# Gathered-expert MLP: six of eight second-table inner products as GpSimd products summed by ScalarE

## The edit

Of the eight inner products with the rows of the second table, DVE keeps heads 6 and 7. For heads 0 to 5 GpSimd multiplies `hg` with the gathered row, in place in GB, and ACT copies the product onto itself with its accumulator on, which writes the sum into `lin`. GpSimd's loop is turned so that the products of tile t come after the gathers of gathB for tile t and of gathA for tile t + 1; the order of the gathers among themselves stays. On ACT the six sums stand ahead of the `hgT` copy. On DVE the `yield`s that stood between the inner products stand together behind the two that are left, followed by the wait for ACT's last sum.

```diff
             NT = 32
+            SHARED = 6
...
# dve_peer
-                    for h in range(8):
+                    for h in range(SHARED, 8):
                         dve.wait_ge(*PR.act.has("hg", t))
                         dve.wait_ge(*GAT[1][h].has(t))
-                        if h > 1:
+                        if h > SHARED + 1:
                             dve.wait_ge(*PR.dve.has("lin2", t, h - 2))
                         dve.tensor_tensor_reduce(out=(hacc, jk)[h % 2][:, :], in0=hg[:, :], in1=GB[:, h, 0:512], scale=1.0,
                                                  scalar=0.0, op0=ALU.mult, op1=ALU.add, accum_out=lin[:, 8 + h:9 + h]).then_inc(
                             *PR.dve.tick("lin2", t, h))
-                        if h % 2:
-                            yield
+                    for _ in range(4):
+                        yield
                     dve.wait_ge(*PR.dve.has("lin2", t, 7))
+                    dve.wait_ge(*PR.act.has("lin2", t, SHARED - 1))
                     dve.tensor_tensor(lin[:, 8:16], lin[:, 8:16], gt_[:, :], ALU.mult).then_inc(*PR.dve.tick("lout", t))
# act_peer
                     act.wait_ge(*PR.dve.has("lin2", t - 1, 7))
+                    act.wait_ge(*PR.pool.has("prod", t - 1, SHARED - 1))
                     act.wait_ge(*PR.dve.has("hacc", t, 7))
                     act.activation(hg[:, :], hacc[:, :], ACT.Gelu).then_inc(*PR.act.tick("hg", t))
...
+                    for h in range(SHARED):
+                        act.wait_ge(*PR.dve.has("lout", t - 1))
+                        act.wait_ge(*PR.pool.has("prod", t, h))
+                        act.activation(GB[:, h, 0:512], GB[:, h, 0:512], ACT.Copy, accum_out=lin[:, 8 + h:9 + h]).then_inc(
+                            *PR.act.tick("lin2", t, h))
                     act.wait_ge(*PR.pe.has("out", t - 1))
                     act.wait_ge(*PR.pe.has("hgT", t))
                     act.activation(hgT[:, :], psk.tile("hgT", t)[:, :], ACT.Copy).then_inc(*psk.emptied(PR.act, "hgT", t))
# pool
+                pool.wait_ge(*PR.dve.has("idx", 0))
+                for h in range(8):
+                    gather(pool, 0, 0, h)
                 for t in range(NT):
-                    pool.wait_ge(*PR.dve.has("idx", t))
-                    for h in range(8):
-                        if t:
-                            pool.wait_ge(*(PR.dve.has("hacc", t - 1, h) if h else PR.dve.has("hid", t - 1)))
-                        gather(pool, 0, t, h)
                     for h in range(8):
                         pool.wait_ge(*PR.dve.has("oacc", t - 1, h))
                         gather(pool, 1, t, h)
+                    if t + 1 < NT:
+                        pool.wait_ge(*PR.dve.has("idx", t + 1))
+                        for h in range(8):
+                            pool.wait_ge(*(PR.dve.has("hacc", t, h) if h else PR.dve.has("hid", t)))
+                            gather(pool, 0, t + 1, h)
+                    for h in range(SHARED):
+                        pool.wait_ge(*PR.act.has("hg", t))
+                        pool.wait_ge(*GAT[1][h].has(t))
+                        pool.tensor_tensor(GB[:, h, 0:512], hg[:, :], GB[:, h, 0:512], ALU.mult).then_inc(
+                            *PR.pool.tick("prod", t, h))
```

## The computation

```python
def _L1_ffn_ref(x, Wq, keys, W_in, W_out, in_a, in_b, out_a, out_b):
    # x: [4096 tokens, 256]; 8 heads, top 1 of 128x128 key pairs each
    ...
    A_in, B_in = in_a[indices], in_b[indices]      # 256 and 512 wide
    A_out, B_out = out_a[indices], out_b[indices]  # 512 and 256 wide
    gate = relu(scores)
    hidden = x @ W_in.T                            # 512 wide
    lin = einsum('bnd,bnhkd->bnhk', x, A_in) * gate
    hidden = hidden + einsum('bnhk,bnhkd->bnd', lin, B_in)
    hidden = gelu(hidden)
    out = hidden @ W_out.T
    lout = einsum('bnd,bnhkd->bnhk', hidden, A_out) * gate   # the inner products changed here
    return out + einsum('bnhk,bnhkd->bnd', lout, B_out)
```

## Baseline

| | |
|---|---|
| median of 3 runs | 4627.91 us (4625.25 to 4630.49) |
| profiled execution | 4623.66 us, span 4621.9 us |
| busy, share of the span | PE 83%, DVE 56%, ACT 35%, POOL 21% |
| busy in a stretch of layer 1, 1650 to 1900 us of the span (250 us) | DVE 215.95 us, PE 176.42 us, POOL 115.23 us, ACT 57.74 us |

### Profiler output for the unedited kernel

The page is one execution under the profiler, slowest core; times in us unless marked ns, Lnnn a source line. Parts: engine busy times, 40 slices in busy tenths (PEclk is TensorE's granted clock), DMA queues, the critical chain, the costliest instruction groups (busy, mean ns, idle before and its releaser), DMA issues.

```text
span 4621.9 us, 47802 instructions
## 1 busy us (share of the span) xinstructions
PE 3835.5 (83%) x17684; PEld 2090.3 (45%) x17684; DVE 2610.5 (56%) x6011; ACT 1612.1 (35%) x2238; POOL 988.3 (21%) x884
## 2 busy tenths in 40 slices
PE   8899997586776667677789999998788888888888
PEld 6577774253332333233356666665233333333332
DVE  4434334548998888888732322325645755665571
ACT  2333332232222222221222322222155555455557
POOL 1511111405444444444312222220000000000000
PEclk7899998788888888888789999998799999999999
DMA  4455550116555455455400000000000000000000
GB/s 147 149 200 200 201 198 23 51 65 181 170 167 158 146 162 165 152 158 158 157 12 1 0 1 0 1 4 16 0 1 1 1 1 5 10 5 1 1 1 19
DMA packets 96153, 356.63 MB, mean 77 GB/s; under 512 B 15440, under 2 KB 42720, under 8 KB 85936
## 3 DMA queue, kind: packets, MB, share of 16 engines
q0 software_dynamic: 57328, 301.90, 20.3%
q1 hardware_dynamic: 37504, 49.58, 3.2%
q10 hardware_dynamic: 1088, 2.10, 0.1%
HBM read 322.32 MB, written 31.20 MB: 76 GB/s over the span
## 4 chain that ended last, share of the span: by engine, by line
PE 58%; DVE 27%; ACT 8%; issue 5%; POOL 0%; DMA 0%; DVEq 0%; POOLq 0%; ACTq 0%; SPq 0%
PE ps L171 47%; DVE pm L2221 7%; PE ps L2044 5%; PE ps L1663 2%; ACT P L2356 2%; DVE mi L1351 2%; DVE oacc L1421 2%; DVE hacc L1392 2%; DVE tm L1281 1%; DVE mx L1347 1%; PE ps L1704 1%; DVE hacc L1408 1%; DVE jk L1408 1%; PE ps L536 1%; DVE QS L2209 0%
## 5 line engine op out<-in xcount | busy, mean ns | idle before, releaser
L2221 DVE TENSOR_REDUCE pm<-ps 128x2 f32<-128x1024 f32 (+3 forms) x640 | 658.5, 1062 | 251.3 <-PE ps L171 248.1
L2356 ACT ACTIVATE P<-ps 128x1024 f32<-128x1024 f32 (+3 forms) x640 | 561.9, 899 | 391.0 <-PE ps L171 389.7
L1534 POOL DMA_INDIRECT gathB<-in_tab,idx x256 | 289.4, 1130 | 557.5 <-DVE oacc L1421 506.9
L171 PE MATMUL ps<-QS,KS 64*128 64x512 f32 (+3 forms) x1280 | 270.7, 433 | 79.3 <-DVE pm L2221 63.9
L171 PE MATMUL ps<-KS,QS 64*128 64x512 f32 (+3 forms) x1280 | 288.1, 452 | 53.2 <-DVE pm L2221 38.1
L1534 POOL DMA_INDIRECT gathA<-in_tab,idx x256 | 285.0, 1113 | 217.0 <-DVE gte L1365 115.9
L2044 PE MATMUL ps<-P,Va 128*32 128x512 f32 (+3 forms) x2560 | 309.5, 551 | 3.2 <-ACT P L2356 2.4
L171 PE MATMUL ps<-f,K 128*128 128x512 f32 x1024 | 264.5, 412 | 7.4 <-POOL f L1851 5.4
L171 PEld LDWEIGHTS ps<-KS,QS 64*128 64x128 f32 x1280 | 122.3, 189 | 289.0 <-DVE pm L2221 109.4
L171 PE MATMUL ps<-WS,xn 128*128 128x512 f32 x512 | 247.5, 624 | 0.0
L171 PEld LDWEIGHTS ps<-f,K 128*128 128x128 f32 x1024 | 201.2, 197 | 63.7 <-POOL f L1851 8.2
(11 more groups left out here) (361 smaller groups left out, 7078.9 us busy)
## 6 DMA issues: line engine op xcount, KB each, us to landing
xs_sorted<-zero SPq DMA_DIRECT2D x1, 9088.0 KB, 33.3
xs<-xs_sorted SPq DMA_DIRECT2D x71, 128.0 KB, 3.1
ys_sorted<-ys SPq DMA_DIRECT2D x71, 128.0 KB, 1.8
gathA<-in_tab,idx POOLq DMA_INDIRECT x256, 5.3
gathB<-in_tab,idx POOLq DMA_INDIRECT x256, 5.0
out<-xT SPq DMA_DIRECT2D x8, 512.0 KB, 3.1
xT<-in_x SPq DMA_DIRECT2D x4, 512.0 KB, 9.1
xT<-in_x ACTq DMA_DIRECT2D x4, 512.0 KB, 8.8
```

What stands on the lines that cost most here:

```text
L171: m = pe.matmul(out, w, x, start=start and i == 0, stop=stop and i == len(pairs) - 1, skip_group_check=True)
L1534: pool.indirect_dma_start(out=(GA, GB)[half][:, h, :], out_offset=None, in_=d[f"tab{half}"], in_offset=bass.IndirectOffsetOnAxis(ap=idx[t ...
L2221: dve.tensor_reduce(pm[:, 2 * pr:2 * pr + 2, qt, c], pairs.tile("s", j, pr, qt, c)[:, :, 0:w], AX.X, ALU.max).then_inc(*pairs.emptied(PP.d ...
L2356: act.activation(P_[:, :, off:BW], pairs.tile("s2", j, n, kt, pr)[:, :, off:BW], ACT.Exp).then_inc(*pairs.emptied(MN.act, "s2", j, n, kt, pr))
```

## Forecast, written ahead of the run

DVE, fullest engine in layer 1 (216 of 250 us), was taken to bound it: 3.7 us per tile saved, 1.9 lost to ACT's standing still, about 1.8 left, 57 us over 32 tiles; 4628 - 57 = 4571 us, between 4520 and 4632.

## Measured

About level: a run takes 0.31% more time than it did.

| | before | after |
|---|---|---|
| median, 24 runs each | 4626.46 us (4620.62 to 4639.12) | 4640.51 us (4630.83 to 4655.82) |
| ratio to before | | 1.0031, 95% interval 1.0025 to 1.0037 |
| span of the profiled execution | 4621.9 us | 4638.7 us |
| busy over the span: DVE, ACT, POOL | 2610.5, 1612.1, 988.3 us | 2595.7, 1732.6, 1224.3 us |

The kernel became slower by 0.31%, some 14 us, where 57 us less had been forecast. DVE lost 192 inner products, and still its busy time fell by only 14.8 us.

A forecast was written before the change was run, and what follows sets the result against it.

The forecast's parts named there:

- six inner products fewer save 118 us: DVE in layer 1: about 0.62 us each, 3.7 us per tile, 118 us over 32 tiles, if nothing else binds.
- six fit behind the gathers: GpSimd in layer 1: six products of 1.27 us behind sixteen gathers of 22.5 us, with gaps some 8.5 us.
- taken alone: GpSimd's loop per tile: with products, last sum and first oacc step 32.6 us, hidden under a DVE period of 35.0 us.
- ACT's standing still and the longer loop: Layer 1: ACT waits for the products, delaying the hgT copy and DVE's mamba step; estimated at 1.9 us per tile.
- The way to the other side: Layer 1 slower: products about 2 us each, mamba step late, loop past 39 us, about 4645 us; slower by over 0.2%: 0.12.
- The late mamba step: DVE in layer 1, slower case: mamba step served only after ACT's sums; with stretched products the loop passes 39 us.

## Looking back

### Why the forecast gain did not come

**The main cause.** The products that moved to GpSimd hold up the engine that they were taken from. While GpSimd streams a product (two tensors read from SBUF, one written), a DVE operation on tensors that all lie in SBUF stands still. In the trace of the kernel after, five groups of unchanged DVE operations grew by 102 us: the conv step of the mamba branch (a scaled tensor of 128x512 added to another) from 752 to 1293 ns in the mean, with the longest at 8304 ns; a cast of 16 columns from 172 to 916 ns. Against this stand the 118 us of inner products taken away, 192 times 0.615 us. With GpSimd kept about as long by small gathers instead, and every wait left as it was, the large operations were back at their old durations, the cast at 223 ns, and the kernel took 4595.2 us against 4640.5. With the products there and ACT's sums left out it took 4619.3 us, and with small gathers in the place of those products 4541.3 us. So the streaming costs 45 us beside ACT's waits and 78 us without the sums on ACT. It is not the only cost, but the one that turns the gain into a loss: without it the change would have been 31 us faster than before.

The Trainium skill, "SBUF — State Buffer", section "SBUF: two separate sides", says that DVE and GpSimd share a pair of SBUF ports as an exclusive lock, taken by DVE operations in a two-port mode or with two SBUF inputs, and that the one that starts first has it for its whole instruction while the other blocks. The trace agrees on which operations are held: the conv step and `u` times `tm` (both of the mamba branch, two SBUF inputs) and the cast and the scaling by a constant column (one input) were held, and the maxima from PSUM and the operations with one PSUM input were not; that the one-input operations ran in a two-port mode is not shown. On two points it shows something else. DVE was held not for the 1.27 us of one product but, in 22 of 23 cases, until the whole run of six was over (a cast that began 2.15 us into the run ended 0.03 us behind it). And the start that the trace records did not decide: eight of these 22, seven conv steps and one scaling, are recorded as starting 0.17 to 0.57 us before the run, and were held to its end all the same.

Step by step, what the prediction said:

- *DVE sets the pace of layer 1, and six inner products fewer save 118 us.* Right: with them gone and nothing put elsewhere DVE's busy time in layer 1 fell by 118.8 us, its idle time grew by 8.0, and the kernel was 109 us faster (99 to 118).
- *A product takes 1.27 us on GpSimd, and six fit behind the gathers.* The duration was right (1269 ns), and they did fit: ahead of the next gathB gather GpSimd still waited 4.3 to 21.1 us for DVE in every tile. From this it was concluded that, "taken alone", the products hide. This is the step that failed. It asked only whether GpSimd had the time, and not what DVE is doing in these 7.4 us. The cost of the products to DVE has no term in the sum; it measured 45 us as the last thing added, and 103 us in DVE's busy time.
- *ACT's standing still and the longer loop cost 1.9 us per tile, 61 us.* The mechanism was right and the size some 17 us too small: with small gathers for products the kernel was 31 us faster than before instead of 109, so these waits cost 78 us, 2.4 us per tile. Alone the sums cost 27 us and the occupation of GpSimd 25 us; together they cost more than the two added up (78 against 52 us; by the lengths of layer 1, 77 against 62). The waits say why: ACT stands between GpSimd's end and DVE's next mamba step. DVE waited 39.2 us for ACT ahead of `u` times `tm` with both, 15.3 us with the sums alone and 12.1 us with GpSimd's occupation alone.
- *The way to the other side: products stretched to 2 us each beside DVE's traffic.* Contention was named, with the sign on the wrong engine. All but two of the 192 products kept their time, 1251 to 1297 ns, and DVE's operations were the ones that stretched. The late mamba step, the other half of this case, was real. That the time given for it, 4645 us, is near the measured one is luck.

Taken one after the other: 109 us gained, 78 us given back by the waits, 45 us by the held DVE operations, 14 us slower. These are differences of successive runs and add up by themselves; what bears them out is DVE's own time in layer 1. There the change took 15.6 us off its busy time (118.8 us of work gone, 103.2 us of holding added) and put 32.8 us on its idle time, which makes layer 1 17.2 us longer. The two costs overlap, which is why the 103 us of holding are not all seen in the time: an operation that is held also covers a wait for ACT that would have followed (32.8 us of additional idle time with the products, 81.9 us when they do not stream).

What stays open: whether products spread out singly between gathers, instead of six in a row, would let DVE in between them. It was not tried.

### What to carry to other kernels

Before work is moved from DVE to an idle GpSimd, look in the timeline at what DVE would run beside it: if these are operations on SBUF alone, the moved work is paid for twice, and 1.27 us on GpSimd for 0.62 us saved on DVE can lose even with GpSimd half idle. Spare time of the receiving engine is not enough. The trace suggests putting such work where DVE reads PSUM or waits, and a short helper step on an engine with a fixed order (here six sums on ACT, 27 us by themselves) behind what the bottleneck next needs from that engine, lest its wait be passed on; neither was tried here.

### What the runs showed of the hardware

- A run of back-to-back products on GpSimd held DVE's SBUF operations to its end in 22 of 23 cases, up to 8304 ns for one of 752 ns, also where the DVE operation was recorded as starting up to 0.57 us before the run. DVE's loads of eight values (MATCH_VALUE_LOAD, which read SBUF and write no tensor) were not held: 93 ns at most in 170 of them beside a product, 93 ns at most in the kernel before.
- The products were hardly slowed in turn: 1269 ns in the mean, as against 1265 ns for an operation of the same shape elsewhere. The exception is the 23rd case, beside one of DVE's inner products: it took 1742 ns for 685, and two products took 1759 and 1704 ns.
- Issuing indirect gathers did not hold DVE's large operations: beside sixteen or twenty-two of them per tile the conv step stayed at 752 ns, 753 at most in the run with twenty-two. The cast of 16 columns went from 172 to 223 ns in the mean with twenty-two.
- ACT's sum of 512 columns with its accumulator took 618 ns, and 187 ns more for the read of the accumulator; back to back one took 0.61 us in all, as the read overlapped the next.
